# A continuous-filter layer and a Chebyshev graph layer on ranked adjacency rows: set-up, sorting rounds, splits, transposes, evacuations and row copies put in other steps

**Trace summary.** How to read it: one execution, slowest core, us unless ns; L and a number is a source line. 1 busy time by engine, 2 the same in 40 slices (tenths; PEclk the granted TensorE clock), 3 DMA queues, 4 the chain that set the end, 5 groups by cost and what they waited for, 6 DMA issues and landing times.

```text
span 508.3 us, 5897 instructions
## 1 busy us (share of the span) xinstructions
PE 342.4 (67%) x2069; PEld 182.5 (36%) x2069; DVE 215.3 (42%) x587; ACT 206.2 (41%) x265; POOL 144.4 (28%) x212
## 2 busy tenths in 40 slices
PE   5865463565695995998900000896966689999994
PEld 3521111011121221222200000222944679999994
DVE  6444322356656465254100070295334332666542
ACT  2443432334656796698800020499202012222211
POOL 1214132214745777104000059100002111333111
PEclk7875566566878798697965555798558565999999
DMA  7003010202130442411111100000000000000101
GB/s 250 3 8 95 1 31 1 81 1 72 39 97 8 116 121 73 119 26 26 25 26 26 22 0 0 0 2 1 1 4 0 1 1 0 22 22 22 43 22 42
DMA packets 24740, 18.41 MB, mean 36 GB/s; under 512 B 19814, under 2 KB 21302, under 8 KB 24710
## 3 DMA queue, kind: packets, MB, share of 16 engines
q1 hardware_dynamic: 21638, 11.58, 8.7%
q0 software_dynamic: 2928, 6.00, 4.2%
q10 hardware_dynamic: 144, 0.43, 0.3%
HBM read 13.90 MB, written 2.10 MB: 31 GB/s over the span
## 4 chain that ended last, share of the span: by engine, by line
PE 28%; issue 23%; POOL 22%; SPq 15%; ACT 5%; DVE 4%; DMA 2%; POOLq 0%; ACTq 0%; DVEq 0%
PE Z L597 17%; SPq L384 15%; POOL V L1409 12%; PE PM L597 8%; POOL sqr L1439 4%; PE Z L828 2%; ACT h L451 1%; ACT t L447 1%; POOL D L338 1%; DMA V<-in_vx 1%; POOL PT L1471 1%; ACT y L457 1%; POOL r L357 1%; ACT PR L487 1%; DMA V<-in_vx,idx 1%
## 5 line engine op out<-in xcount | busy, mean ns | idle before, releaser
L1180 DVE SCALAR_TENSOR_TENSOR PR<-y,PR 128x128 f32<-128x128 f32 (+5 forms) x83 | 52.1, 627 | 89.6 <-ACT y L457 87.8
L457 ACT ACTIVATE y<-Z 128x1024 f32<-128x1024 f32 x44 | 46.7, 1062 | 65.4 <-DVEq L1184 38.9
L1409 POOL DMA_INDIRECT V<-in_vx,idx x61 | 59.5, 975 | 29.2 <-issue 16.4
L441 ACT ACTIVATE e<-Z 128x1024 f32<-128x1024 f32 x44 | 46.1, 1048 | 53.2 <-PE Z L597 53.2
L597 PE MATMUL Z<-e,cw 64*64 64x512 f32 x352 | 63.4, 797 | 5.8 <-ACT t L447 5.8
L447 ACT ACTIVATE t<-Z 128x1024 f32<-128x1024 f32 x44 | 46.5, 1057 | 49.6 <-PE Z L597 49.6
L597 PE MATMUL Z<-h,cw 64*64 64x512 f32 x352 | 57.8, 733 | 0.0
L597 PE MATMUL Z<-wu,h 128*128 128x128 f32 x196 | 42.9, 325 | 9.5 <-ACT h L529 4.5
L451 ACT ACTIVATE h<-t 128x1024 f32<-128x1024 f32 x44 | 48.1, 1094 | 0.1
L597 PE MATMUL Z<-PT,cq 99*128 99x512 bf16 x88 | 32.4, 456 | 23.1 <-DVE PT L951 20.9
L597 PE MATMUL PTPf<-cw,sqr 128*128 128x64 f32 x2 | 0.7, 448 | 65.6 <-POOL sqr L1439 65.6
(11 more groups left out here) (189 smaller groups left out, 508.0 us busy)
## 6 DMA issues: line engine op xcount, KB each, us to landing
LT<-in_at SPq DMA_DIRECT2D x8, 512.0 KB, 3.7
PR<-in_at SPq DMA_DIRECT2D x8, 256.0 KB, 5.6
X<-V SPq DMA_DIRECT2D x122, 16.0 KB
out_y<-X SPq DMA_DIRECT2D x7, 256.0 KB, 2.6
V<-in_vx,idx POOLq DMA_INDIRECT x61, 2.6
cw<-in_c_w ACTq DMA_DIRECT2D x1, 417.5 KB, 3.2
cl<-in_c_l SPq DMA_DIRECT2D x1, 416.0 KB, 5.8
cq<-in_c_q SPq DMA_DIRECT2D x1, 288.0 KB, 4.4
```

Source lines behind the costliest of these rows:

```text
L441: nc.scalar.activation(e[:, k, :], Z0[:, :], ACT.Exp).then_inc(S["s_e"], 1)
L457: nc.scalar.activation(y[:, k, :], Z2[:, :], ACT.Exp).then_inc(S["s_y"], 1)
L1180: ins = V_.scalar_tensor_tensor(dst, src, 1.0, dst, ALU.add, ALU.mult)
L1409: G.indirect_dma_start(V[:, a, :], None, vx_r, bass.IndirectOffsetOnAxis(ap=idx[:, a - FIX:a - FIX + 1], axis=0))\
```

**Starting point.**

| | before |
|---|---|
| median of three runs | 510.18 us |
| profiled execution's own time | 510.52 us |
| its span | 508.3 us |
| granted TensorE clock, mean | 0.736 of full speed |
| PE busy | 342.4 us (67%) |
| DVE busy | 215.3 us (42%) |
| ACT busy | 206.2 us (41%) |
| POOL busy | 144.4 us (28%) |
| copies of features to X (X<-V) | 122 DMAs of 16 KB |

**Task.**

```python
LOG2, ssp = log(2), lambda v: softplus(v) - LOG2
e_k = exp(-10 * (adj[..., None] - centers) ** 2)          # 150 centers, 0.1 apart
h   = ssp(einsum('bijk,kf->bijf', e_k, W1) + b1)
w_l = ssp(einsum('bijf,fg->bijg', h, W2) + b2)
x = layernorm(x + sum(x[:, :, None, :] * w_l, axis=2))     # first layer
deg = sum(adj, -1); d = deg ** -0.5
L = eye - d[:, :, None] * adj * d[:, None, :]
T = [eye, L, 2 L L - eye, 2 L T2 - L]                      # four Chebyshev orders
out = einsum('kbnm,bmc->kbnc', T, x) contracted with weight, plus bias
x = layernorm(x + out)                                     # second layer
```

**Change tried.** The first two loads go out on two queues. The feature copies of a set of tiles are issued as soon as that set has landed, instead of all behind the last set. The two powers of 64 partitions become one of 128 partitions, and the sums that feed it stand in step 31 instead of 34; VectorE spreads its result in step 41, and TensorE turns the roots behind the loop instead of in step 37. Block 4 is split by VectorE in step 5, and GpSimd's gathers are divided among the blocks in another way. Sorting rounds, ranking, name rows, transposes and evacuations stand in other steps. The set-up products of TensorE have another order, and four dummy products go.

```diff
-TURN_BEGIN = {5: 3, 7: 4, 10: 5, 13: 6, 17: 7, 25: 8, 33: 9}
-EVAC_STEP = {1: 2, 4: 3, 6: 4, 9: 5, 12: 6, 16: 7, 24: 8, 32: 9}
+TURN_BEGIN = {5: 3, 7: 4, 10: 5, 14: 6, 18: 7, 26: 8, 34: 9}
+EVAC_STEP = {1: 2, 3: 3, 5: 4, 8: 5, 12: 6, 16: 7, 24: 8, 32: 9}
-ROUND_STEPS = {3: range(3, 4), 4: range(4, 6), 5: range(6, 8), 6: range(8, 10), 7: range(10, 14), 8: range(15, 22),
-               9: range(22, 30)}
+ROUND_STEPS = {3: range(1, 2), 4: range(3, 5), 5: range(5, 7), 6: range(7, 11), 7: range(10, 15), 8: range(15, 22),
+               9: range(22, 29)}
...
 # SyncE
-            for i2 in range(2):
-                sp.dma_start(V[64 * i2:64 * i2 + 64, 0:FIX, 0:N], vx[:, i2:2 * FIX:2, 0:N]).then_inc(s_row[0], 16)
+            sp.dma_start(V[0:64, 0:FIX, 0:N], vx[:, 0:2 * FIX:2, 0:N]).then_inc(s_row[0], 16)
...
             for n in range(1, len(SETS)):
-                sp.wait_ge(s_row[n], 16 * SETS[n][1])
+                first, size = SETS[n]
+                sp.wait_ge(s_row[n], 16 * size)
                 sp.dma_start(LT[:, 8 * n - 8:8 * n, :], at[:, 8 * n - 8:8 * n, :]).then_inc(s_adjn[n - 1], 16)
+                for a in range(first, first + size):
+                    for i2 in range(2):
+                        sp.dma_start(X[2 * a + i2:2 * a + i2 + 1, :, :], V[64 * i2:64 * i2 + 64, a, N:W])\
+                            .then_inc(S["s_x"], 16)
-            for a in range(FIX, TILES):
-                for i2 in range(2):
-                    sp.dma_start(X[2 * a + i2:2 * a + i2 + 1, :, :], V[64 * i2:64 * i2 + 64, a, N:W])\
-                        .then_inc(S["s_x"], 16)
 # ScalarE
+            act.dma_start(V[64:128, 0:FIX, 0:N], vx[:, 1:2 * FIX:2, 0:N]).then_inc(s_row[0], 16)
...
 # TensorE
-                if q == 37:
-                    transpose_roots()
...
             layer2(UNITS - 1)
-            row_degrees(UNITS - DEG0 - 4, B).then_inc(S["s_deg"], 1)
+            transpose_roots()
+            row_degrees(DEGS, B).then_inc(S["s_deg"], 1)
...
 # VectorE
+            def spread_roots():
+                dve.wait_ge(S["s_sqd"], 1)
+                for i2 in range(2):
+                    k = slice(64 * i2, 64 * i2 + 64)
+                    last = V_.tensor_copy(sqr[k, i2::2], sqd[k, :])
+                last.then_inc(S["s_sqr"], 1)
...
+                if q == 5:
+                    split(4)
...
-                if q == UNITS - 10:
+                if q == UNITS - 13:
                     ranked_roots()
-                if q == UNITS - 6:
-                    roots_by_graph()
+                if q == UNITS - 3:
+                    spread_roots()
...
 # GpSimd
             gather_rows(3, 11)
             block(3)
-            gather_rows(11, 15)
-            block(4)
-            gather_rows(15, 20)
+            gather_rows(11, 21)
             block(5)
-            gather_rows(20, 24)
+            gather_rows(21, 27)
             block(6)
-            gather_rows(24, 36)
+            gather_rows(27, 39)
             block(7)
-            gather_rows(36, 60)
+            gather_rows(39, 60)
             block(8)
             gather_rows(60, TILES)
             block(9)
             pool.wait_ge(S["s_degr"], 1)
-            for i2 in range(2):
-                k = slice(64 * i2, 64 * i2 + 64)
-                G.tensor_tensor(sqr[k, i2::2], degr[k, :], phalf[k, :], ALU.pow).then_inc(S["s_sqr"], 1)
+            G.tensor_tensor(sqd[:, :], degr[:, :], phalf[:, :], ALU.pow).then_inc(S["s_sqd"], 1)
```

**Effect.** Change in run time: -24.1%.

The changed kernel takes 387.8 us (median of 4 runs, 386.07 to 392.08), against 510.47 us for the kernel before on the same chip: a ratio of 0.7592 with a 95% interval of 0.7552 to 0.7631. By the ratio it is faster by 122.9 us, where 81 us were forecast, and it lies outside the range of 410 to 446 us.

What follows compares the result with a forecast made beforehand. Bound by waits in program order, not a full engine: 510.2 us less 65.3 us for two standstills gives 444.9 us; some 15 us from the loop's first half and about 1 us from set-up give 429 us, range 410 to 446 us.

Steps and rivals of the forecast that it cites:

- The two late waits: ScalarE's loop standstills of 38.88 us (feature copies) and 26.45 us (roots from two powers) both go: 65.3 us.
- The front: First half of the loop: moved sorting rounds, VectorE split, evacuations and transposes give back about half of 29.3 us, some 15 us.
- The split row: TensorE's 29.3 us wait in six transposes for blocks GpSimd has not yet split; about half should come back.
- The set-up: Before the loop: the set-up and the two loads together give about 1 us.
- The strongest way to a slower kernel: Moved sorting rounds and VectorE's extra split hold the loop for rows not yet landed: 516 us; slower had chance 0.02.

Runs made afterwards that it cites:

- the late parts: Feature copies issued set by set and one power in step 31, roots turned behind the loop, added to the kernel before: 441.2 us, ratio 0.8554.

**Why the gain was half as large again as predicted.**

**Main cause.** The change makes the kernel 122.9 us faster in two parts. Taking the feature copies and the roots off the loop, with nothing else changed, gave 0.8554 of the time before (0.845 to 0.8658), 73.8 us of 510.5. The new order of the front, the loop up to unit 37 with its set-up (sorting, transposes, evacuations, ranks, gathers), gave the other 49.1 us on top. Copies and power were not tried apart. The engines have nearly the same work as before (TensorE 2,065 products instead of 2,069): engines that work in program order stand less for one another.

**The two late waits: right.** The prediction said that ScalarE's standstills of 38.9 and 26.4 us, for the feature copies and for the roots, would both go, 65.3 us in all. In the two traces, the way from the first exp of unit 37 to that of unit 39 took 74.7 us before and 7.3 us after, 67.4 us less, and with the copies and the power alone it took 7.3 us too. The copies were expected to be done near 220 us or sooner; with the old front the last was issued by 219.75 us, with the new one by 174.64 us. One power over 128 partitions was expected to last as long as one over 64: 10.98 us, against 11.52 and 10.57 us.

The copies now run among the gathers and hardly slow them: the gathers' median from issue to landing was 2.6 us before and 2.7 us after (the longest 4.6 and 6.1 us), and GpSimd's median for one was 946 ns in both. The Trainium skill, page "DMA: Bandwidth & Descriptors", section "Issuing engines are not separate DMA queues", says that DMAs of all issuing engines interleave on the same 16 DMA engines, by which copies among the gathers could slow these. Little of that shows here.

**The front: the term that was mis-sized.** The prediction took one row, TensorE's 29.3 us of waiting for GpSimd's splits, and half of it, 15 us, as what the moved sorting rounds, splits, evacuations and transposes could give, and 1 us for the set-up. The new front gave 49.1 us in their place. Unit 37 began 55.2 us earlier than before, of which 4.3 us came with the copies and the power already. The split row fell only by 11.2 us, and TensorE's wait for splits on VectorE rose by 4.5 us beside it. The parts below were added one after the other, so each holds for its place in this order, and by the intervals of the ratios each is uncertain by some 5 to 6 us (an estimate); the figure in brackets is the lead at unit 37 in the traces. What the sum left out:

- Sorting rounds moved ahead were worth 0.8554 - 0.8222 = 0.0332 of the time before, 16.9 us (14.4 us): GpSimd had waited for VectorE's sorts, which stood just before the split that needs them. With the rounds moved, this wait fell from 76.2 to 63.7 us, and TensorE's wait for GpSimd's splits from 31.0 to 21.3 us.
- Earlier evacuations and later transposes were worth another 11.8 us (15.6 us). TensorE had waited 20.9 us for evacuations, a row of the same list that the sum did not use. With the rounds moved alone, block 3 was transposed by 57.64 us and copied out only at 64.21 us, 0.21 us behind a product that stood ahead of it and for which VectorE had waited. The Trainium skill, page "PSUM — Partial Sum Buffer", section "Engine vs sequencer instructions", says that VectorE's queue is strict FIFO. The trace agrees, with this copy.
- Ranking and the division of the gathers were worth 8.1 us together (13.1 us), too close to the spread of the runs to be split.
- The set-up, put at 1 us, was worth 12.3 us (7.9 us). Of this lead 6.4 us stand at the first exp, at 13.58 us instead of 19.95 us with all but the set-up changed: TensorE had transposed block 0 at 16.21 us behind other set-up products and four dummies, though it was split by 9.63 us, and now does so at 8.77 us. With the second load queue VectorE's first sort starts 1.0 us earlier (4.75 instead of 5.76 us). The first gather also starts earlier, at 25.66 us instead of 36.48 us; what that adds was not tried apart.

**What should have been priced.** The sum of the pauses was in the trace before. From unit 0 to unit 37 the loop took 252.71 - 19.37 = 233.3 us, while 37 units at the undisturbed 3.66 us take 135.4 us: at most 97.9 us were there to be won, over three times the row that was used. After the change 48.5 us of it are left (183.9 - 135.4), and the loop starts 5.8 us sooner. One wait row gave too little. A likely reading, which no run isolates, is that a late block is felt several times: for its split, for its evacuation, and then while the next unit's short products and exps follow one another without overlap, with TensorE at a lower clock. The windows from 25 to 130 us, before and after (time, then busy us and count of PE, PEld, DVE, ACT and POOL, then granted clock, DMA share and GB/s):

```profile
25.00:130.00 105.00, 60.72 (x266) 15.50 (x262) 43.87 (x182) 40.37 (x42) 30.06 (x67) 0.60 0.13 35
```

```profile
25.00:130.00 105.00, 79.97 (x429) 19.59 (x429) 70.75 (x284) 69.67 (x73) 57.70 (x99) 0.79 0.36 74
```

ScalarE runs 73 instructions where it ran 42, and the granted clock is 0.79 instead of 0.60. How much of the gain the clock gives back by itself was not isolated.

**The strongest way to a slower kernel**, moved rounds and an added split that hold VectorE for rows not yet landed, did not come: VectorE's wait for gathered rows is 12.1 us before and 16.8 us after.

**The parts do not simply add.** The new front with the copies, the powers and the roots' turn in their old places gave 1 - 0.9205 = 0.0795, 40.6 us, though it gives 49.1 us on top of the late parts. With the 122 copies still behind the last gather, the earlier loop stood 47.88 us for them instead of 38.88 us.

**What to carry to other kernels.**

Where engines work in program order, look at the whole pause of the engine that sets the pace: elapsed time of the stretch less its units at the undisturbed step. While that step stays the same, it is an upper bound of what a new order can give there: of 97.9 us, 49.4 us came. A single row of the waits can mislead both ways. The row of 29.3 us stood beside a gain of 49.1 us, and another row that fell by 13.2 us, when the ranking was moved, brought about 4 us in the median, since a stage moved alone can uncover the wait for the next one in the chain of sort, split, transpose and evacuation. And issue a long series of small copies as their data lands: 122 of them behind the last one were 80 us of queue, which a faster front cannot shorten.

**What was not expected of the hardware.**

TensorE's products cost nearly twice as much just behind a pause as in the flow. In the kernel with the rounds moved, eight 64x512 f32 products took 1.99 us at 45.09 us, behind a wait of 4.54 us, and 1.09 us at 58.54 us, when TensorE had worked without a gap since that wait. Two windows of that kernel (columns as in the windows above):

```profile
44.10:57.60 13.50, 13.45 (x53) 3.47 (x54) 3.12 (x12) 6.81 (x7) 3.33 (x13) 0.50 0.27 67
58.50:61.20 2.70, 2.68 (x19) 0.53 (x18) 2.06 (x9) 2.19 (x3) 1.01 (x1) 0.99 0.00 0
```

The granted clock is 0.50 in the first and 0.99 in the second: the clock's two levels, 1.2 and 2.4 GHz. Behind the next wait, of 3.85 us, the same products took 1.99 us again, at 65.65 us. So a pause in the front can cost more than its own length; whether every pause there did was not measured.
